# Values projected once for all heads, maxima turned as bfloat16 parts, and experts' first products over 28 rounds

### Which function is being tuned?

```python
x = _layernorm(src, ln1_g, ln1_b)
q = (x @ wq).reshape(Bs, Ss, H, HD)          # 16 heads of 8
k = (x @ wk).reshape(Bs, Ss, H, HD)
v = (x @ wv).reshape(Bs, Ss, H, HD)
p = (pe @ wp).reshape(2 * Ss - 1, H, HD)
ac = jnp.einsum('bihd,bjhd->bhij', q, k)
bd_full = jnp.einsum('bihd,phd->bhip', q, p)
rel = jnp.arange(Ss)[:, None] - jnp.arange(Ss)[None, :] + (Ss - 1)
bd = bd_full[:, :, jnp.arange(Ss)[:, None], rel]
att = jax.nn.softmax((ac + bd) * scale, axis=-1)
src = src + jnp.einsum('bhij,bjhd->bihd', att, v).reshape(Bs, Ss, Ds) @ wo
x2 = _layernorm(src, ln2_g, ln2_b)
sel = jax.nn.sigmoid(x2 @ sel_w)
scores, idx = jax.lax.top_k(sel, K)          # K = 4 of 32
gate = (jax.nn.one_hot(idx, E, dtype=sel.dtype) * scores[..., None]).sum(-2)
h = jax.nn.relu(jnp.einsum('bsd,edh->bseh', x2, keys))
moe_out = jnp.einsum('bseh,ehd,bse->bsd', h, values, gate)
return src + moe_out
```

### Which lines change?

Values: one projection of all 16 heads, four products of 128 columns in the opening, in place of one projection of 4 heads for each turn; one tile `v_aug` for all heads, one ScalarE copy, and other constant fills of it on GpSimd. Maxima: VectorE writes them to a small float32 tile and then the high part and the rest as bfloat16 into the wide tile, and four products with a bfloat16 identity stand in place of the float32 transposes; the identity is made by a ScalarE copy; the wait for the wide tile to be free moves from the first maximum to the spreading. Experts: the twenty later first products come at five in seven rounds, so the last is issued in round 27, and VectorE makes the low parts of experts 29 and 31 too, which GpSimd made before.

```diff
...
         all_split = [c.values[:, T * n:T * n + T].bitcast(BF16).rearrange("p (k t) -> p k t", k=2) for n in range(SPLITS)]
         q_parts, k_parts = (ph.sb(f"{n}_parts", [P, TURNS, 2, T], BF16) for n in "qk")
         qs, ks = ([a[:, u] for u in range(TURNS)] for a in (q_parts, k_parts))
-        vaug = [ph.sb(f"v_aug{p}", [P, NT, HG, 32]) for p in range(2)]
+        vaug = ph.sb("v_aug", [P, NT, TURNS * HG, 32])
         half = ph.sb("turned_halves", [P, 2, 2, 2, T])
         rot = ph.sb("rot", [P, HG, T])
         rot_hi, rot_lo = ([ph.sb(f"rot_{n}{p}", [P, HG, T], F16) for p in range(3)] for n in ("hi", "lo"))
-        mx_part = ph.sb("mx_part", [P, NT, 2, 2], BF16)
-        max_wide = ph.sb("max_wide", [P, NT, 2, 2, HR])
+        row_max = ph.sb("row_max", [P, NT, 2, 2])
+        max_wide = ph.sb("max_wide", [P, NT, 2, 2, HR], BF16)
+        ident_b = ph.sb("rel_ident_b", [P, P], BF16)
         probs = [ph.sb(f"probs{p}", [P, HG, T]) for p in range(3)]
         av = ph.sb("av", [P, T])
         rden = ph.sb("rden", [P, T])
...
             "rough", "maxed", "mx_high", "mx_wide", "max_turned", "q_final"))
         scored, exped, weighed, av_copied, den_ready, den_log, den_inv, avn_ready, o_ready, added = (ph.sem(f"p2_{n}") for n in (
             "scored", "exped", "weighed", "av_copied", "den", "den_log", "den_inv", "avn", "o", "added"))
+        ident_ready = ph.sem("p2_ident_ready")
         N_TABLES = 3
 
         def n_score(t, j, pair, rr):
...
             def _(pool):
                 first.gpsimd(pool)
                 nc.gpsimd.memset(max_wide[:], 0.0).then_inc(set_up, 1)
-                for p in range(2):
-                    nc.gpsimd.memset(vaug[p][:], 0.0).then_inc(set_up, 1)
                 pool.wait_ge(wp_here, 16)
                 nc.gpsimd.tensor_copy(wp_split[0][:], wp_whole[:]).then_inc(wp_done, 1)
                 pool.wait_ge(wp_done, 1)
...
                 nc.gpsimd.tensor_copy(wp_split[1][:], wp_rest[:]).then_inc(wp_done, 1)
                 pool.wait_ge(wp_done, 3)
                 nc.gpsimd.tensor_tensor(wp_split[2][:], wp_rest[:], wp_split[1][:], ALU.subtract).then_inc(wp_done, 1)
-                pool.wait_ge(set_up, 3)
-                for p in range(2):
-                    nc.gpsimd.memset(vaug[p][:, :, :, 8:9], 1.0).then_inc(set_up, 1)
+                nc.gpsimd.memset(vaug[:, :, :, 8:32], 0.0).then_inc(set_up, 1)
+                pool.wait_ge(set_up, 2)
+                nc.gpsimd.memset(vaug[:, :, :, 8:9], 1.0).then_inc(set_up, 1)
                 pool.wait_ge(angle_split, 1)
                 nc.gpsimd.tensor_tensor(angle_lo[:], angle_k[:], angle_hi[:], ALU.subtract).then_inc(set_up, 1)
 
...
                     for n in range(2):
                         nc.tensor.matmul(all_ps[n], w[:, W_ALL + P * n:W_ALL + P * n + P], c.normed[:], start=True, stop=True).then_inc(all_ready, 1)
 
-                def project_v(u):
-                    if u:
-                        pe.wait_ge(q_final, 2 * u)
-                    else:
-                        pe.wait_ge(all_less_h, 2)
+                def project_v():
+                    pe.wait_ge(all_less_h, 2)
                     for j in range(NT):
-                        last = nc.tensor.matmul(misc_ps[:, 32 * j:32 * j + 32], c.normed[:, P * j:P * j + P],
-                                                w[:, W_V + 32 * u:W_V + 32 * u + 32], start=True, stop=True)
+                        last = nc.tensor.matmul(misc_ps[:, P * j:P * j + P], c.normed[:, P * j:P * j + P],
+                                                w[:, W_V:W_V + P], start=True, stop=True)
                     last.then_inc(v_ready, 1)
 
                 def turn(u, s):
...
 
                 def turn_maxima(u, pair):
                     pe.wait_ge(mx_wide, 2 * u + pair + 1)
-                    if pair == 0:
-                        pe.wait_ge(v_copied, u + 1)
+                    if u == 0 and pair == 0:
+                        pe.wait_ge(ident_ready, 1)
+                    if u == 0 and pair == 0:
+                        pe.wait_ge(v_copied, 1)
                     else:
-                        pe.wait_ge(q_final, 2 * u + 1)
+                        pe.wait_ge(q_final, 2 * u + pair)
                     for k in range(NT):
-                        last = nc.tensor.transpose(misc_ps[:, P * k:P * k + P], max_wide[:, k, pair].rearrange("p a b -> p (a b)"), c.ident)
+                        last = nc.tensor.matmul(misc_ps[:, P * k:P * k + P], max_wide[:, k, pair].rearrange("p a b -> p (a b)"), ident_b[:],
+                                                start=True, stop=True)
                     last.then_inc(max_turned, 1)
 
                 def by_position(t, j, pair, rr, start):
...
 
                 def weigh_v(t, j):
 
-                    if j == 0:
-                        pe.wait_ge(v_copied, t + 1)
-                        if t:
-                            pe.wait_ge(added, t)
+                    if j == 0 and t:
+                        pe.wait_ge(added, t)
                     pe.wait_ge(exped, max(n_score(t, j, pair, 1) for pair in range(2)))
                     for r in range(HG):
-                        last = nc.tensor.matmul(av_ps[32 * r:32 * r + 32, :], vaug[t % 2][:, j, r], probs[(4 * t + j) % 3][:, r],
+                        last = nc.tensor.matmul(av_ps[32 * r:32 * r + 32, :], vaug[:, j, HG * t + r], probs[(4 * t + j) % 3][:, r],
                                                 start=(j == 0), stop=(j == NT - 1))
                     last.then_inc(weighed, 1)
 
...
                 keep_warm(SPLIT_WARM_PRODUCTS, score_ps[0])
                 turn(0, 2)
                 turn(0, 3)
-                project_v(0)
-                pe.wait_ge(set_up, 6)
+                project_v()
+                pe.wait_ge(set_up, 4)
                 pe.wait_ge(angle_split, 1)
                 pe.wait_ge(first.ident_here, 16)
                 for k in range(NT):
...
                             turn_maxima(t, 1)
                         if n == 1 and t:
                             denominators(t - 1)
-                        if n == 2 and t + 1 < TURNS:
-                            project_v(t + 1)
                         if n == 3 and t:
                             project_out(t - 1)
                         if n == 4:
...
                     act.wait_ge(all_less_h, n + 1)
                     nc.scalar.activation(all_split[1][:, n], all_rest[:, n], ACT.Copy).then_inc(all_m, 1)
 
-                def copy_v(u):
-                    act.wait_ge(v_ready, u + 1)
-                    nc.scalar.activation(vaug[u % 2][:, :, :, 0:8], misc_ps[:, 0:P].rearrange("p (j r e) -> p j r e", j=NT, r=HG),
+                def copy_v():
+                    act.wait_ge(v_ready, 1)
+                    nc.scalar.activation(vaug[:, :, :, 0:8], misc_ps.rearrange("p (j g e) -> p j g e", j=NT, e=8),
                                          ACT.Copy).then_inc(v_copied, 1)
 
                 def narrow(u, r):
...
                 narrow(0, 1)
                 middle_of_all(0)
                 middle_of_all(1)
-                act.wait_ge(set_up, 5)
-                copy_v(0)
+                act.wait_ge(first.consts_here, 16)
+                nc.scalar.activation(ident_b[:], c.ident, ACT.Copy).then_inc(ident_ready, 1)
+                act.wait_ge(set_up, 3)
+                copy_v()
                 narrow(0, 2)
                 narrow(0, 3)
                 narrow(1, 0)
...
                             copy_av(t - 1)
                         if n == 1 and t:
                             invert_denominators(t - 1)
-                        if n == 2 and t + 1 < TURNS:
-                            copy_v(t + 1)
                         step = narrow_in_round(t, n)
                         if step:
                             narrow(*step)
...
                     last.then_inc(halves, 1)
 
                 def maxima(u, pair, k):
-                    if u and k == 0:
-                        dve.wait_ge(max_turned, 2 * (u - 1) + pair + 1)
                     for rr in range(2):
                         dve.wait_ge(rough, n_rough(u, pair, k, rr))
-                        nc.vector.tensor_reduce(max_wide[:, k, pair, rr, 8:9], rough_banks(u, k)[rr], AX_X, ALU.max).then_inc(maxed, 1)
+                        nc.vector.tensor_reduce(row_max[:, k, pair, rr:rr + 1], rough_banks(u, k)[rr], AX_X, ALU.max).then_inc(maxed, 1)
 
                 def spread_maxima(u, pair):
 
 
                     dve.wait_ge(maxed, n_rough(u, pair, NT - 1, 1))
+                    if u:
+                        dve.wait_ge(max_turned, 2 * (u - 1) + pair + 1)
+                    else:
+                        dve.wait_ge(set_up, 1)
                     high = max_wide[:, :, pair, :, 8]
-                    nc.vector.tensor_scalar(mx_part[:, :, pair], high, 1.0, None, ALU.mult).then_inc(mx_high, 1)
```

(17 more changed lines are left out.)

### Where does the old version spend its time?

One profiled execution on the slowest core, in us unless ns is written; L12 is line 12 of the kernel. 1 busy time (PEld: TensorE's weight loads), 2 busy tenths in 40 slices (PEclk: granted clock), 3 DMA queues, 4 the chain that ended last, 5 costly groups with the idle time before them and its releaser, 6 DMA issues. The chain is left out here.

```text
span 392.7 us, 6024 instructions; the slowest of 8 cores (388.5 to 392.7 us)
## 1 busy us (share of the span) xinstructions
PE 357.3 (91%) x2164; PEld 179.5 (46%) x2164; DVE 258.0 (66%) x477; ACT 217.9 (55%) x473; POOL 149.5 (38%) x154
## 2 busy tenths in 40 slices
PE   5988879999999998988999899887999998999995
PEld 4553333343342324433444466553356763356762
DVE  0599867786476432749974399946868636868632
ACT  2741333464665764678884545613588453588453
POOL 4075443463100000038895155202855401855410
PEclk9999999999999999999999999999999999999999
DMA  7685980000000000991000000000030000030000
GB/s 158 177 218 100 342 232 0 1 3 0 2 0 2 1 0 3 284 326 69 0 0 3 1 0 2 0 2 0 12 70 16 2 0 2 13 70 16 3 0 27
DMA packets 8406, 21.14 MB, mean 54 GB/s; under 512 B 1420, under 2 KB 5004, under 8 KB 7596
## 3 DMA queue, kind: packets, MB, share of 16 engines
q1 hardware_dynamic: 8232, 20.62, 19.0%
q10 hardware_dynamic: 144, 0.13, 0.1%
HBM read 16.69 MB, written 2.88 MB: 50 GB/s over the span
## 5 line engine op out<-in xcount | busy, mean ns | idle before, releaser
L796 ACT ACTIVATE probs<-psum 128x512 f32<-128x512 f32 x64 | 37.6, 597 | 42.1 <-PE psum L612 36.9
L888 DVE TENSOR_REDUCE max_wide<-psum 128x1 f32<-128x512 f32 x64 | 40.9, 682 | 13.6 <-PE psum L595 13.1
L1039 POOL TENSOR_TENSOR hidden_parts<-hidden_gated,hidden_parts 128x512 f16<-128x512 f32 x28 | 34.3, 1244 | 25.5 <-ACT hidden_parts L1116 25.5
L2089 ACT ACTIVATE l_probs<-psum,l_negmax,l_rq 128x128 f32<-128x128 f32 x64 | 28.5, 462 | 5.7 <-DVE l_negmax L2170 5.7
L503 POOL TENSOR_TENSOR rot<-turned_halves 128x512 f32<-128x512 f32 x16 | 20.4, 1294 | 18.2 <-DVE turned_halves L880 18.2
L1194 DVE TENSOR_TENSOR hidden_gated<-hidden,psum 128x512 f32<-128x512 f32 x32 | 21.2, 682 | 8.0 <-PE psum L1058 3.9
L509 POOL TENSOR_TENSOR rot_lo<-rot,rot_hi 128x512 f16<-128x512 f32 x16 | 18.3, 1153 | 19.4 <-ACT rot_hi L789 19.4
L1794 POOL TENSOR_TENSOR l_probs<-l_probs,l_prob_inverse 128x256 f32<-128x256 f32 x32 | 18.9, 612 | 16.8 <-DVE l_prob_inverse L2175 16.8
L610 PE MATMUL psum<-rot_hi,angle_hi 128*128 128x512 f16 x64 | 24.6, 385 | 0.0
L611 PE MATMUL psum<-rot_lo,angle_hi 128*128 128x512 f16 x64 | 24.3, 379 | 0.0
L612 PE MATMUL psum<-rot_hi,angle_lo 128*128 128x512 f16 x64 | 24.3, 379 | 0.0
(11 more groups left out here) (347 smaller groups left out, 872.7 us busy)
## 6 DMA issues: line engine op xcount, KB each, us to landing
l_weights<-in_l_weights SPq DMA_DIRECT2D x2, 2075.5 KB, 19.5
keys<-in_keys SPq DMA_DIRECT2D x1, 2048.0 KB, 12.3
values<-in_values SPq DMA_DIRECT2D x1, 2048.0 KB, 19.2
values<-values SPq DMA_DIRECT2D x14, 128.0 KB, 2.3
l_consts<-in_l_consts SPq DMA_DIRECT2D x1, 1104.0 KB, 10.1
ss_weights<-in_ss_weights SPq DMA_DIRECT2D x1, 812.0 KB, 6.5
q_slots<-values SPq DMA_DIRECT2D x6, 128.0 KB, 4.6
k_slots<-values SPq DMA_DIRECT2D x6, 128.0 KB, 4.7
```

What stands on the lines that cost most here:

```text
L796: nc.scalar.activation(probs[(4 * t + j) % 3][:, 2 * pair + rr], score_banks(t, j, pair)[rr], ACT.Exp, scale=SCALE).then_inc(exped, 1)
L888: nc.vector.tensor_reduce(max_wide[:, k, pair, rr, 8:9], rough_banks(u, k)[rr], AX_X, ALU.max).then_inc(maxed, 1)
L1039: nc.gpsimd.tensor_tensor(hg_parts[x % (BEHIND + 1)][:, 1], hg[x % BEHIND][:], hg_parts[x % (BEHIND + 1)][:, 0], ALU.subtract).then_inc(po ...
L2089: last = nc.scalar.activation(probs[u % 2][:, slot], score[u % 2][n][:, P * e:P * e + P], ACT.Exp, bias=negmax[u % 2][:, slot:slot + 1], s ...
```

### How fast was the old version?

| | before |
|---|---|
| median of 3 runs | 394.11 us (393.52 to 395.6) |
| profiled execution, its own time | 394.43 us |
| its slowest core's span | 392.7 us |
| granted clock, all cores | 0.995 to 1.000 |
| TensorE busy | 357.3 us (91%) |
| VectorE busy | 258.0 us (66%) |
| ScalarE busy | 217.9 us (55%) |
| GpSimd busy | 149.5 us (38%) |

### Faster or slower?

The kernel now needs 1.1% less time.

The changed kernel takes 390.04 us (389.48 to 391.03), the kernel before 394.39 us; the ratio is 0.989, with a 95% interval of 0.9857 to 0.9924. That is 4.35 us faster. Both are medians of four executions; the table of the time before has three of its four. The slowest core's span in the profile is 387.7 us.

What follows compares the result with a forecast made beforehand. TensorE was taken to bound the relative attention, busy 75.70 of 76 us. Projections -2.4, opening +0.3, maxima -1.4 and experts -0.8 sum to -4.3 us, so 389.8 us; range 387.6 to 392.4.

Steps and rivals of the forecast that it cites:

- the values with their opening: Value projections: three removed from TensorE's queue, -2.4 us, and the wider one that stays, +0.3 us.
- The engine that bounds it: Relative attention, 60 to 136 us: TensorE busy 75.70 of 76 us, so work taken off its queue shortens the time.
- The projections: Relative attention: three of four value projections go, each holding TensorE's queue 0.81 us, together 2.4 us less.
- a freed slot that only uncovers the wait for a maximum: Relative attention: exception under which work taken off TensorE's queue saves no time; no size given.
- The opening: Opening: the value projection that stays is four times as wide, its ScalarE copy longer, in a stretch not full; 0.3 us charged.
- The maxima: Relative attention: a group of four turned tiles takes 0.28 us, not 0.49; seven of eight groups count, 1.4 us less.
- The experts: Experts' rounds: sooner first products save perhaps 0.3 us, the end about 0.5 us more; 0.8 us in all.
- lighter last rounds: End of the experts' rounds: lighter last rounds and the last low part on VectorE together save about 0.5 us.
- the idle of 2.79 us: Experts' early rounds: TensorE's one long idle, before 178.64; first products issued sooner fill perhaps 0.3 us of it.
- The way to the other side: ScalarE falls behind in experts' rounds, attention maxima come too late: 4.3 us given back and 2 more, 396 us; slower 0.04.

### Why the forecast came out right, and where two of its terms were off

The forecast was 389.8 us, from a sum of -4.3 us; measured were 390.04 us against 394.39, -4.35 us. The main cause is the shorter TensorE queue in the relative attention: the stretch from the joint query and key projection to the last denominators' product fell from 133.0 to 129.35 us by the median of the cores, 3.6 us. Some 1.6 us of it are two of the three later value projections, and 2.0 us the eight groups of turned maxima. The rest, some 0.7 us, fits what the experts' rounds lost, 0.6 to 1.1 us by core. That the sum was so close is partly luck, as two terms missed in opposite ways: the values with their opening were forecast at 2.1 us and gave 1.7, the maxima at 1.4 and gave up to 2.0.

- **The engine that bounds it.** The forecast took TensorE's queue as the bound in the attention, from 75.70 busy us in 76. That held for what mattered: with the three later projections put back as products alone, with no copies and no reader, 1.6 us came back in the stretch. But the figure hid a place where TensorE waited. The Trainium skill, page "Perfetto Trace Analysis", section "Identifying the Most-Contended Engine", says that the busy share of products is no good measure of how near TensorE is to its limit, because products are pipelined. This case's traces agree, and here the share made the queue look fuller than it was: a product of 512 columns is shown with 0.39 us and two in a row with 0.60, so one costs 0.21 there, and the window before had only 0.3 us of idle, though its third projection was worth nothing. In the changed kernel, with 1.1 us of idle in the window, one step between rounds could be cut from 3.59 to 2.37 us by moving an instruction on another engine.
- **The projections: 2.4 us forecast, 1.6 measured.** This is the term that was mis-sized. Each of the three projections that went was priced at 0.81 us by its time in the queue. Two were worth that (two steps of 3.18 us became 2.39 and 2.37), and the third nothing (3.75 us with it, 3.75 without it). In turn 2 VectorE and ScalarE split expert weights between their own work. Before the change VectorE, in program order, waited 1.96 us for a high part that ScalarE made behind the inversion of the denominators, so the maxima of the round were taken 2.1 us after TensorE began the rough scores (107.44 to 109.53), and TensorE could not go on. The third projection filled that wait. With that one high part made ahead of the inversion in the changed kernel, the stretch lost 1.0 us more. The forecast named this risk, a freed slot that only uncovers the wait for a maximum, but charged nothing for it. It had measured one projection, in turn 1, and multiplied by three.
- **The opening: 0.3 us charged, nothing measured.** With the values' change alone the first rough scores came 0.1 us later, but the rounds began as early as before, 28.5 us after the joint projection. Which engine sets the pace there was not tested.
- **The maxima: 1.4 us forecast, 1.8 to 2.0 measured.** A group of four takes 0.24 us in place of 0.49; the forecast had guessed 0.28 and left one group of eight out. With the maxima's change alone the stretch lost 1.8 us, and with it on top of the values' change 2.0. Both halves of a product got shorter: loads from 140 to 98 ns, products from 273 to 219 ns. For the loads, the Trainium skill, page "TensorE: Matmul & The Clock Gate", section "Weight-path perf modes — Fast Weight Load (FWL) and DoubleRow", says that the faster load is on for 128 weights of a type other than float32; the trace agrees in direction.
- **The experts: 0.8 us forecast, 0.6 to 1.1 measured, by core.** These figures are of the stretch from the first gate product to the first sum with the residual. On cores where no weight transfer is late it fell from 44.0 to 43.4 us, and that needs the low parts on VectorE: with those of experts 29 and 31 back on GpSimd and the new rate of first products kept, it was 43.9, as TensorE waited 0.21 and 0.31 us for GpSimd near the end. The forecast's lighter last rounds thus gave nothing by themselves. The low parts without the new rate were not run. On cores where the transfer is late the stretch lost 1.1 us: with ScalarE's split of the late weights begun 4.9 us after the first gate product it was 45.4 us before and 44.3 after. The new rate has half of that: with the split begun at 5.5 us, 46.0 before became 45.4 by the new rate alone. First products issued sooner are then done before the wait and not after it; a split that waits for nothing began 3.3 us after the first gate product before, and 3.7 with the new rate. The forecast took the idle of 2.79 us, of which it filled 0.3, for one of the early rounds in general. It was the slowest core's wait of 2.6 us for the transfer passed on, and a core without that wait had 0.36 us there.
- **The way to the other side did not come.** It was that ScalarE falls behind in the experts' rounds and that shorter rounds meet late maxima. The experts' change alone gave 393.34 us against 394.28 (ratio 0.9974, interval 0.9951 to 0.9996), and late maxima cost only the third projection's share.

The profiles of the two kernels differ by 5.0 us on the slowest core, more than the times do. Part is chance: that core waited 2.6 us for the weight transfer before and 0.8 after, and other cores 0 to 2.2 and 0 to 1.9. The split of 4.35 us into 3.6 and the rest rests on the attention's stretch, which is equal on all cores to 0.1 us after the change; the profiles give the experts' part only by core. What decides on which core the transfer is late stays open.

### What carries over to other kernels?

The time of a repeated instruction in the queue of the engine that bounds is its price only where that engine does not wait just behind it: look at each place it stands, not at one, and above all at rounds where a neighbour engine has side work. When two engines work on side work together in program order, the slower one's place in its queue delays the main work of the other; a side instruction put ahead of a long dependent pair can be worth more than the product taken off TensorE (1.0 us for one swap here, against 0.8 for a projection). Where a helper engine keeps up on average, look at the last rounds, when the main engine has less to do in each: there the helper's own length can set the pace (1.28 us for one low part on GpSimd here, and TensorE waited 0.5 us in all).

### What did the runs show of the hardware?

A plain bfloat16 product with an identity turned a 128 by 128 tile in 0.06 us of TensorE's queue (0.24 us for four), and a float32 transpose in 0.12 us (0.49 us for four). Nearly all the steps between rounds repeat to 0.05 us between kernels and chips, while the slowest core's time spreads over 0.9 to 5.5 us from one execution of a kernel to the next, so a part worth 1.6 us was plain in a stretch of the trace, and not in a median of times (390.23 us with it, 390.04 without it).
